# A graph layer's edge loop: ReLU as a maximum with zeros in PSUM, and every tile gathered by GpSimd

**Trace summary.** How to read it: one execution, slowest core, us unless ns; L and a number is a source line. 1 busy time by engine, 2 the same in 40 slices (tenths; PEclk the granted TensorE clock), 3 DMA queues, 4 the chain that set the end, 5 groups by cost and what they waited for, 6 DMA issues and landing times.

```text
span 5317.2 us, 55762 instructions
## 1 busy us (share of the span) xinstructions
PE 2042.1 (38%) x10696; PEld 1807.5 (34%) x10696; DVE 1726.2 (32%) x1991; ACT 138.7 (3%) x258; POOL 2887.9 (54%) x3047
## 2 busy tenths in 40 slices
PE   2336454333333333334334333333434333343455
PEld 1225344333323323323323232332323223343344
DVE  2424234233232332332333323233232333342333
ACT  2311000000000000000000000000000000000000
POOL 5443523565555555555556555555555555555565
PEclk6667567666766666766666666666666666666676
DMA  4311111222222222221222212222222222232222
GB/s 122 100 41 51 55 46 52 62 61 63 60 58 64 60 58 62 60 65 55 61 64 61 65 56 61 64 60 64 59 61 64 60 64 60 72 94 77 77 77 64
DMA packets 174198, 342.86 MB, mean 64 GB/s; under 512 B 83543, under 2 KB 95623, under 8 KB 173515
## 3 DMA queue, kind: packets, MB, share of 16 engines
q0 software_dynamic: 97248, 199.36, 14.3%
q1 hardware_dynamic: 57877, 125.02, 7.3%
q10 hardware_dynamic: 18774, 15.81, 1.0%
HBM read 327.11 MB, written 12.81 MB: 64 GB/s over the span
## 4 chain that ended last, share of the span: by engine, by line
SPq 47%; issue 34%; another core or an unknown queue 9%; DVE 4%; PE 3%; POOL 1%; DMA 1%; ACT 1%; DVEq 0%; ACTq 0%; POOLq 0%
SPq L359 38%; SPq L355 6%; PE pre L558 1%; SPq L435 1%; SPq L403 1%; PE seg L611 1%; DVE h_space L1103 1%; POOL rows L472 1%; DVE x_all L1049 1%; DVE space L1089 1%; POOL x_all L472 0%; PE spare L656 0%; DVE rows L1049 0%; SPq L378 0%
## 5 line engine op out<-in xcount | busy, mean ns | idle before, releaser
L472 POOL DMA_INDIRECT rows<-table,index x1466 | 1395.3, 952 | 1368.4 <-PE seg L611 536.2
L558 PE MATMUL pre<-w_attr_sb,attrs 128*128 128x256 f32 x3126 | 1047.0, 489 | 2731.3 <-DMA attrs<-in_attr 2176.8
L472 POOL DMA_INDIRECT x_all<-table,index x1493 | 1415.8, 948 | 1018.0 <-issue 474.2
L558 PEld LDWEIGHTS pre<-w_attr_sb,attrs 128*128 128x128 f32 x3126 | 729.1, 246 | 2882.7 <-issue 2669.6
L1049 DVE TENSOR_TENSOR rows<-pre,rows 128x1024 f32<-128x1024 f32 x189 | 230.9, 1222 | 1463.6 <-DMA rows<-table,index 806.3
L1049 DVE TENSOR_TENSOR x_all<-pre,x_all 128x1024 f32<-128x1024 f32 x192 | 234.9, 1224 | 1423.4 <-DMA x_all<-table,index 800.1
L611 PEld LDWEIGHTS seg<-space,rows 128*128 128x128 f32 x3178 | 444.0, 214 | 86.0 <-issue 70.4
L611 PE MATMUL seg<-space,rows 128*128 128x80 f32 x3178 | 432.2, 292 | 74.8 <-issue 74.7
L1103 DVE TENSOR_REDUCE h_space<-space 128x240 f32<-128x1920 f32 x130 | 437.7, 3367 | 0.0
L611 PEld LDWEIGHTS seg<-space,x_all 128*128 128x128 f32 x3072 | 419.3, 210 | 39.4 <-issue 23.3
L611 PE MATMUL seg<-space,x_all 128*128 128x80 f32 x3072 | 404.7, 289 | 23.6 <-issue 23.6
(11 more groups left out here) (84 smaller groups left out, 666.1 us busy)
## 6 DMA issues: line engine op xcount, KB each, us to landing
attrs<-in_attr SPq DMA_DIRECT2D x130, 768.0 KB
x_all<-table SPq DMA_DIRECT2D x3008, 0.5 KB
rows<-table SPq DMA_DIRECT2D x2816, 0.5 KB
rows<-table ACTq DMA_DIRECT2D x2688, 0.5 KB
x_all<-table ACTq DMA_DIRECT2D x2496, 0.5 KB
x_all<-table,index POOLq DMA_INDIRECT x1493
rows<-table,index POOLq DMA_INDIRECT x1466
table<-rows SPq DMA_DIRECT2D x20, 224.0 KB
```

Of the source, the lines that this page charges most:

```text
L472: pool.indirect_dma_start(slot_rows(j)[:, t, :], None, source, bass.IndirectOffsetOnAxis(index[0:EDGES, j, t:t + 1], 0))\
L558: return pe.matmul(columns(j, q, PAIR)[:, two * 2 * D:(two + 1) * 2 * D], attrs[:, j % 2, start:start + EDGES], w_attr_sb[:, :], start=Tru ...
```

**Starting point.**

| what | before |
|---|---|
| median of 3 executions | 5324.85 us (5321.68 to 5328.99) |
| the profiled execution: its time, its span | 5318.91 us, 5317.2 us |
| busy: GpSimd (POOL) | 2887.9 us, 54% |
| busy: TensorE (PE), its weight loads (PEld) | 2042.1 us, 1807.5 us |
| busy: VectorE (DVE) | 1726.2 us, 32% |
| busy: ScalarE (ACT) | 138.7 us |
| mean DMA rate | 64 GB/s |
| indirect gathers from the table, from `x` | 2959, 80 |
| single-row transfers, SyncE and ScalarE | 5824, 5184 |
| start of the first gather from the table | 379.8 us |

**Task.**

```python
def _L0_gnn_ref(x, edge_index, edge_attr, msg_w1, msg_b1, msg_w2, msg_b2, ...):
    row, col = (edge_index[0], edge_index[1])
    m_in = jnp.concatenate([x[row], edge_attr], axis=1)
    h = jax.nn.relu(m_in @ msg_w1 + msg_b1)
    messages = h @ msg_w2 + msg_b2
    aggregated = jax.ops.segment_sum(messages, col, num_segments=x.shape[0])
    u_in = jnp.concatenate([x, aggregated], axis=1)
    u = jax.nn.relu(u_in @ upd_w1 + upd_b1)
    return u @ upd_w2 + upd_b2

h = jnp.maximum(_layernorm(x, axis=-1), 0.0)
x = x + _L0_gnn_ref(h, ...)
```

**Change tried.** The last tile of every block is gathered by GpSimd like the others, and the transfers of single rows by SyncE and ScalarE are gone, with the table of their offsets and the waits for them. The ReLU of the pairs after the tenth is no longer `tensor_scalar` with the constant 0 on rows in SBUF, but `tensor_tensor` with the maximum of the rows and column 0 of `iota_ps`, which lies in PSUM and holds 0, read with a stride of zero.

```diff
@@ load_block (SyncE)
                 load_attr(i, j)
-                fetch_rows(sp, 0, i, j, 0, 1)
@@ SyncE, before its edge loop
-            sp.wait_ge(offsets_made, 1)
-            for k in range(UNROLL):
-                sp.wait_ge(table_stored[k], 16 * len(CUT) * GBODIES)
@@ gather_block (GpSimd)
-                    gather(table, j, range(q * PAIR, q * PAIR + gathers(i, j, q)))
+                    gather(table, j, range(q * PAIR, q * PAIR + tiles_of(b, q)))
@@ ScalarE
-            act.wait_ge(offsets_made, 1)
-            for k in range(UNROLL):
-                act.wait_ge(table_stored[k], 16 * len(CUT) * GBODIES)
-            for j in range(EARLY, SLOTS):
-                fetch_rows(act, 1, 0, j, 0, 1)
-            with act.Fori(1, ROUNDS) as i:
-                for j in range(SLOTS):
-                    fetch_rows(act, 1, i, j, 0, 1)
@@ sum_rows (VectorE)
-                    dve.wait_ge(gathered[j][q], landings(i, j, q))
-                    if q == PAIRS - 1 and single(i, j):
-                        dve.wait_ge(rows_landed[j], singles(i, j) * (16 * P))
+                    dve.wait_ge(gathered[j][q], i * (16 * PAIR) + 16 * tiles)
@@ relu_rows (VectorE)
-                dve.tensor_scalar(hidden, hidden, 0.0, None, ALU.max).then_inc(hidden_relued, 1)
+                dve.tensor_tensor(hidden, hidden, iota_ps[:, 0:1].to_broadcast([P, tiles_of(b, q) * D]), ALU.max).then_inc(hidden_relued, 1)
```

More of the change, by code:

```diff
@@ L21 @@
 AHEAD = 5
[L22 to L26, removed]
 LEAD = 3
@@ L42, in after, with gnn_layer @@
     return step + (CREDIT + 1 - back)
-def gnn_layer(nc, x, src, src_last, src_rows, dst_rows, dst_cols, attr, attr_last, w_src, w_attr, b_msg1, w_msg2_t, b_msg2, w_node, w_agg, b_upd1,
+def gnn_layer(nc, x, src, src_last, dst_rows, dst_cols, attr, attr_last, w_src, w_attr, b_msg1, w_msg2_t, b_msg2, w_node, w_agg, b_upd1,
               w_upd2, b_upd2, out):
@@ L176, in gnn_layer @@
         rel = sb("rel", [P, PAIR])
-        offsets = sb("offsets", list(src_rows.shape), I32)
         pre = ps("pre", [P, 2, 1024])
@@ L243, in gnn_layer @@
         index_next_loaded = sem("index_next_loaded")
-        row_index_loaded = sem("row_index_loaded")
-        offsets_made = sem("offsets_made")
-        rows_landed = [sem(f"rows_landed{j}") for j in range(SLOTS)]
         index_early_loaded = sem("index_early_loaded")
@@ L304, in ahead @@
             return (i, j + blocks) if j + blocks < SLOTS else (i + 1, j + blocks - SLOTS)
[L306 to L360, removed]
@@ L395, in _ @@
                 sp.dma_start(tile, source).then_inc(w_late_loaded, 16)
-            sp.dma_start(offsets[:, :], src_rows).then_inc(row_index_loaded, 16)
             def load_index(i, j):
@@ L1216, in edge_loops @@
             def edge_loops(wide):
-                dve.wait_ge(row_index_loaded, 16)
-                dve.tensor_scalar(out=offsets[:, :], in0=offsets[:, :], scalar1=float(ROW_BYTES), scalar2=None, op0=ALU.mult)\
-                    .then_inc(offsets_made, 1)
                 for j in range(SLOTS):
@@ L1320 @@
     width = attr.shape[2]
-    rounds = -(-blocks // SLOTS)
-    lines = np.zeros((rounds - 1, len(SINGLE), EDGES), src.dtype)
-    for c, s in enumerate(SINGLE):
-        for i in range(1, rounds):
-            b = i * SLOTS + s
-            if b < blocks:
-                lines[i - 1, c] = src[(b * TILES_B + TILES_B - 1) * EDGES:(b * TILES_B + TILES_B) * EDGES]
     arrays = {
         "x": x,
-        "src_rows": lines.reshape(rounds - 1, len(SINGLE) * PARTS, BATCH).transpose(1, 0, 2).reshape(len(SINGLE) * PARTS, -1),
         "src": src[:body].reshape(blocks, TILES_B, EDGES).transpose(0, 2, 1), "src_last": src[body:].reshape(-1, EDGES).T,
```

**Forecast.** It took SyncE's single-row transfers as the bound. Blocks at 34.6 us (4383 us), 380 us ahead, about 40 us waiting and 25 us at the end gave 4830 us; a 3.9 us gap gave the predicted 4730 us, range 4380 to 4860.

**Outcome.** The edit saved 11.0% of the run time.

| what | before | after |
|---|---|---|
| median (10 executions each; 5286.70 to 5334.90 and 4711.95 to 4751.53) | 5309.95 us | 4723.42 us |
| ratio to before, 95% interval | | 0.8901 (0.8875 to 0.8927) |
| span of the profiled execution | 5317.2 us | 4725.7 us |
| GpSimd (POOL) busy | 2887.9 us, 54% | 2961.2 us, 63% |
| VectorE (DVE) busy | 1726.2 us | 1914.6 us |

The last row corrects the table ahead of the prediction: 379.8 us there was the first gather in a window that I had cut at 380 us, and it was the 130th gather from the table.

What follows compares the result with a forecast made beforehand.

Steps and rivals of the forecast that it cites:

- That the kernel was bound by single-row transfers and not by the gathers: After the first sixteen blocks: SyncE's queue, mostly single-row transfers, holds 47% of the chain; GpSimd idles nearly half the span.
- That SyncE was the limit, by delaying the attribute loads: Each block's 48 rows took SyncE 34.4 us before the next attribute load could issue; TensorE stood idle 24.4 us.
- What the change adds: 86 gathers at 1.25 us, 107 us; ReLU 1.22 us for 0.70 us, some 200 us on VectorE, off the path.
- What is left afterwards, GpSimd's pace with a pause per block: After the change, 34.6 us a block: 24 gathers at 1.25 us and a gap of about 4.7 us.
- the pause of the loop: Gap at each block's edge within the loop, taken as nearer 3.9 us, which gives 4730 us.
- the sum had been 4830 us: 126.7 blocks at 34.6 us, 4383 us, with 380 us ahead, about 40 us early waiting, 25 us at the end.
- the start: Time before the first table gather, taken as 380 us, ahead of the blocks.
- 126.7 blocks: Number of blocks counted from the first table gather to the end, multiplied by the time per block.
- That GpSimd's pause at the edge of a block mostly stays: Gap at each block's edge, cause unknown, mostly stays; if it went altogether, 30.0 us a block would give 4245 us.
- The way to the other side: SyncE's transfers only filled time set elsewhere; gathers and longer ReLU add up to about 5630 us; chance of slower 0.04.

**Why the prediction was right, step by step.**

**That the kernel was bound by single-row transfers and not by the gathers: right.** The last tile of many blocks was fetched row by row, 128 small transfers issued by SyncE and ScalarE. With those transfers left out altogether and nothing put in their place, the kernel took 4610.3 us beside 5326.9 us. This is the main cause of the measured 587 us (5309.95 to 4723.42 us): 717 us from the end of the row transfers, less 113 us for the 86 gathers that do their work, makes 604 us. The 17 us between that and 587 us are the difference between the two figures for the kernel before, 5326.9 us from one execution and 5309.95 us as the median of ten that lay between 5286.7 and 5334.9 us. SyncE's stream alone ran from 459 to 5099 us of a 5317 us span.

**That SyncE was the limit, by delaying the attribute loads: right but too narrow.** Before, an attribute load left 46.8 us after its buffer was free, afterwards 0.16 us. The prediction gave ScalarE's half of the transfers no part in the cost, though. With SyncE's half left out the time fell only to 5036.7 us, since ScalarE's stream then held 50% of the chain and VectorE waited for its rows; with ScalarE's half left out it fell only to 5065.7 us, SyncE's queue still holding 45%. Two limits lay side by side, and each slowed the other: a transfer took 0.80 us on SyncE with both and 0.75 us with its own alone, on ScalarE 0.78 and 0.75 us. The Trainium skill, page "Trainium Kernel Development and Optimization", section "Key Constraints", says that DMAs issued from the queues of SyncE, ScalarE and GpSimd all run on the same DMA engines, so that issuing from several of them saves only issue time. The trace fits it: SyncE's queue took 7.3% of the DMA engines' time, ScalarE's 1.0% and GpSimd's 14.3%, so the DMA engines were far from full and the spacing of the issues was the limit. Which DMA engine each queue used, no run here shows.

**What the change adds: right.** 86 gathers were priced at 107 us and measured 113 us. The ReLU was priced at 1.22 us for 0.70 us and off the path; it measured 1.221 us, and with the old form put back the kernel took 4717.3 us (ratio 0.8873, 0.8838 to 0.8908) beside 0.8901 (0.8875 to 0.8927) for the whole change. The Trainium skill, page "SBUF — State Buffer", section "SBUF: two separate sides", says that a VectorE operation in a mode that takes both ports keeps GpSimd from writing the descriptors of its DMAs until it ends. This case shows a trace of it and no cost in the time: with the old form put back, the gathers that overlapped a ReLU took 985 ns on average and the others 947 ns, beside the new form 946 and 947 ns. That is 10 us over the whole kernel. That the old form is in such a mode is not shown by a run.

**What is left afterwards, GpSimd's pace with a pause per block: right in kind, and two sizes in it were off, with opposite signs.** I took the pause of the loop as 3.9 us, where the trace shows 4.8 to 4.9 us and 34.6 us a block; the last blocks of the kernel before had shown just this number, and I talked it down. With 4.7 us the sum had been 4830 us; the shorter pause took 100 us off. Against it stood the start: I read the first gather from the table at 380 us. It stood at 180 us, and I had taken the first one inside my own window for the first of all. (The sum's 126.7 blocks are a slip as well: 3045 gathers are 126.9, worth 6 us.) By 660 us, 303 gathers were out; GpSimd then stood still for 94.8 us until TensorE had caught up, and from 756.1 us on 2741 gathers, 114.2 blocks at 34.6 us, ran to 4707 us; 18.6 us later came the end. The sum that holds is 756 + 3951 + 19 = 4726 us, which is 102 us less than the prediction's terms for the start, the blocks at 34.6 us and the end. The predicted 4730 us owes its closeness to luck: the two errors cancel.

**That GpSimd's pause at the edge of a block mostly stays: right, without a reason.** It is not the edge of the block that makes it. With GpSimd let four pairs ahead instead of three, the edge was crossed in 0.30 us, the same pause of 4.9 us came eight gathers later, and the time was 4710.9 us. It ends with TensorE's signal for the sums of a block's first pair, and that signal comes late: in the changed kernel a median of 14.3 us after the trace shows the matmuls done, 4.1 us into GpSimd's pause. The kernel before shows the same, 14.4 us. With three of four attribute products left out it was no less late (4707.6 us). So long as the mechanism isn't known, this is shown only as a coupling: late signals of TensorE and unbroken runs of gathers go together, and even that not for every signal.

**The way to the other side, 5630 us, if the row transfers had only filled time that something else sets: refuted.** Without them the kernel took 4610.3 us.

**What to carry to other kernels.**

Work handed to an idle engine's queue is not free: many small transfers make a stream, and its length is their number times the mean interval between two issues (here 5824 x 0.80 us), behind which every later transfer of that queue waits. Where two engines share such work, leave out each half and then both: the halves gained 282 and 253 us, both together 717 us, which is how two limits side by side look. And when a total is built as "start + blocks x period", count what was done before the start; a window's first row is not the first event.

**What the runs showed of the hardware that I had not expected.**

- Transfers were issued more slowly while GpSimd gathered. In the kernel before, SyncE's row transfers follow each other every 0.90 us on average while gathers run and every 0.49 us once GpSimd has paused for over 1.5 us (medians 0.70 and 0.32 us; intervals under 4 us, from the trace). ScalarE's have means of 0.75 and 0.50 us, and a median of 0.32 us in both. So the mean is not the price of an issue: on SyncE, 2,693 of 5,823 intervals are between 0.2 and 0.4 us, and the 1,384 between 1.2 and 4 us make up 2587 of the stream's 4640 us. One part is the step from one batch of 16 transfers to the next, where SyncE loads the next 16 offsets into registers: 2.8 us on average, beside 0.67 us between transfers of one batch. The rest was not found. TensorE shows it too: with four pairs of lead, single matmuls came 2 to 3 us apart until GpSimd's pause.
- TensorE's semaphore signals can come some 15 us after the matmuls that raise them are shown as ended (2627.4 and 2642.3 us with a quarter of the attribute products), several at once, some 4 us into a pause of GpSimd's gathers. Whether the profiler's own records take part in this was not tried.
- The code of the row transfers was fetched again and again: instruction traffic on queue 14 is 2.23 MB before, 1.27 and 1.26 MB with one half of the transfers left out, 0.22 MB after. What this alone cost was not separated from the issue time.
